# Weights of an attention and expert-choice kernel stored in DRAM block by block, in the order of their transfers

## Chip, cores and metric

The kernel runs on the 8 cores of one Trainium2 chip. Each core works on one of the eight sequences (256 tokens of 128 features) with the same program and its own copy of the weights, and no core waits for another. The metric is the device time in microseconds of the slowest core. It takes in what lies around the instructions of the profile.

## What is computed

From the reference, cut to what matters (per sequence x of 256 x 128, in float32):

```
xn = layernorm(x)
q, k, v = xn @ Wq.T, xn @ Wk.T, xn @ Wv.T          # 8 heads of 128
q, k = rms_norm(q) * gain, rms_norm(k)
attn = softmax(mask(q k^T / sqrt(128)))            # inside chunks of 64 tokens
state = state * gamma + k^T v                      # carried from chunk to chunk, gamma from Wg and bg
y = (attn v + q state) @ Wo.T
probs = softmax(xn @ gate_w)                       # 8 experts
g, m = top_k(probs.T, 64)                          # each expert takes 64 of the 256 tokens
h = gelu(xn[m] @ w1[e]) @ w2[e]                    # 128 -> 512 -> 128
out = x + y + scatter_add(m, g * h)
```

## The kernel before

The program is written out by hand engine by engine. Each engine counts its steps in a semaphore (`pe_step`, `act_step`, `dve_step`, `pool_step`), and the others wait for a named step. Nothing but these waits sets the order between engines.

All transfers are issued by SyncE, on one queue, in the order of its program: `xs` (the sequence and the small gate weights, 140.5 KB), then the first four heads' query weights in two halves of 128 KB (semaphores `load_q0[0]`, `load_q0[1]`), the first four heads' key weights (`load_qk[0][1]`, called k0 below), the last four heads' query weights (`load_qk[1][0]`, q1) and key weights (`load_qk[1][1]`, k1), and then value and output weights of both groups of four heads (`load_vo`), 256 KB each. SyncE then waits for ScalarE's step `cpT`, writes the expert probabilities to DRAM, reads them back to all partitions, and issues four transfers of 512 KB for `w1` and four for `w2` (two experts each).

Every weight tensor in DRAM has 128 rows, one for each SBUF partition. A row of `wq_T`, `wk_T`, `wv` and `wo_T` holds all 8 heads (4 KB), and a row of `w1` and `w2` all 8 experts (16 KB). A transfer takes a part of each row: 2 KB of 4 KB for four heads (1 KB in the two first ones), 4 KB of 16 KB for two experts. In SBUF the part goes to one partition.

Who uses them, in the order that the prediction speaks of:

- TensorE projects the first group's queries (`project_half`, L340) and keys (`project`, L336), multiplies value by output weights (`value_weights`, L350), projects the second group with split operands (`project_split`, L345), and then turns the first group's normalised queries (step `T00q`, `turn`, L356), for which VectorE's `n00q` (L740) must be done.
- ScalarE waits for q1 (`act.wait_ge(load_qk[1][0], 16)`) to copy it into its high part (`wh1q`, L635), does the same with k1 (`wh1k`, L637), and only then, since it works in order, squares the first group's projections (L585, L580). VectorE sums those squares (L736) and scales the heads (L740).
- The w1 and w2 blocks are read by `up` (L430) and `down` (L437) on TensorE.

Of the kernel before, what the change touches and what calls it, by code (L numbers as in the profile page):

```python
# [15 lines left out]
def norm_attention_and_expert_choice_ffn_kernel(  # L16
    nc: bass.Bass,
    xs: bass.AP,
    wq_T: bass.AP,
    wk_T: bass.AP,  # L20
    wv: bass.AP,
    wo_T: bass.AP,
    w1: bass.AP,
    w2: bass.AP,
    out: bass.AP,
    probs_dram: bass.AP,
):
# [6 lines left out]
    ACT = mybir.ActivationFunctionType  # L34
    AX = mybir.AxisListType

    P, H, D = wv.shape
    E, F = w1.shape[1:]
    HT = (xs.shape[1] - (H + E + H + 1)) // D
    T = HT * P  # L40
    FT = F // P
    C = 64
    G = 4
    NG = H // G
    GW = G * P
    K = 2 * T // E
    NB = E * K // P
# [5 lines left out]
    ROOT = math.sqrt(P)  # L53
    assert P == D == 128 and HT == 2 and NG == 2 and T == 4 * C and PE_ == 2 and E == H

# [29 lines left out]
    with ExitStack() as ctx:  # L85
        def sb(name, shape, dt=fp32):
            return ctx.enter_context(nc.sbuf_tensor(name, shape, dt))

        def sem(name):
            return ctx.enter_context(nc.semaphore(name))  # L90
# [8 lines left out]
        wqk_in = sb("wqk_in", [P, 2, H * P])  # L99
        wqk_hl = sb("wqk_hl", [P, 2, 2, H * P], fp32r)  # L100
        wv_in = sb("wv_in", [P, H, D])
        wo_in = sb("wo_in", [P, H, D])
        w1_in = sb("w1_in", [P, E, F])
        w2_in = sb("w2_in", [P, E, FT, D])
# [4 lines left out]
        whole = sb("whole", [P, P], bf16)  # L109
        causal = sb("causal", [P, C])  # L110
        causal_b = sb("causal_b", [P, G * HT, C], bf16)
        tie = sb("tie", [P, HT, T])
# [44 lines left out]

        sq = sb("sq", [P, NG, HT, 2 * G, P])
        junk = sb("junk", [P, NG, HT, 2 * G, P], bf16)
        ahead = sb("ahead", [P, HT, E, T], bf16)  # L160
        ssq = sb("ssq", [P, NG, HT, 2 * G])
        lms = sb("lms", [P, NG, HT, 2 * G])
# [10 lines left out]
        sinv = sb("sinv", [P, NG, G * HT])  # L173
        ex = sb("ex", [P, NG, G * HT, C])
        attn = sb("attn", [P, NG, G * HT, C])
        AT = sb("AT", [P, NG, G, 3, P])
# [10 lines left out]
        load_vo = [[sem(f"load_w{w}{g}") for w in "vo"] for g in range(NG)]  # L187
        load_qk = [[sem(f"load_w{w}{g}") for w in "qk"] for g in range(NG)]
        load_q0 = [sem(f"load_wq0_{half}") for half in range(2)]
        load_1 = [sem(f"load_w1_{i}") for i in range(NB)]  # L190
        load_2 = [sem(f"load_w2_{i}") for i in range(NB)]
# [24 lines left out]
        DB = [bank[4], bank[1]]  # L216
        EB = [bank[2][:, 0:G * C], bank[3][:, 0:G * C]]
        ssum = [bank[2][:, G * C:G * C + G * HT], bank[3][:, G * C:G * C + G * HT]]
# [12 lines left out]
        @block.sync  # L231
        def _(sp):
            sp.dma_start(xs_in[:, :], xs).then_inc(load_x, 16)

            def load_values(g):
                heads = slice(g * G, (g + 1) * G)
                sp.dma_start(wv_in[:, heads, :], wv[:, heads, :]).then_inc(load_vo[g][0], 16)
                sp.dma_start(wo_in[:, heads, :], wo_T[:, heads, :]).then_inc(load_vo[g][1], 16)

            def load_queries_keys(g):  # L240
                for w, w_T in enumerate((wq_T, wk_T)):
                    sp.dma_start(wqk_in[:, w, g * GW:(g + 1) * GW], w_T[:, g * GW:(g + 1) * GW]).then_inc(load_qk[g][w], 16)

            for half in range(2):
                cols = slice(half * GW // 2, (half + 1) * GW // 2)
                sp.dma_start(wqk_in[:, 0, cols], wq_T[:, cols]).then_inc(load_q0[half], 16)
            sp.dma_start(wqk_in[:, 1, 0:GW], wk_T[:, 0:GW]).then_inc(load_qk[0][1], 16)
            load_queries_keys(1)
            load_values(0)
            load_values(1)  # L250

            sp.wait_ge(act_step, act_at["cpT"])
            sp.dma_start(probs_dram, probs_T[:, :]).then_inc(probs_out, 16)
            sp.wait_ge(probs_out, 16)
            for half in range(2):
                experts = slice(half * E // 2, (half + 1) * E // 2)
                sp.dma_start(probs_row[:, experts, :], probs_dram[experts, :].partition_broadcast(P)).then_inc(rows_in[half], 16)
            for i in range(NB):
                sp.dma_start(w1_in[:, 2 * i:2 * i + 2, :], w1[:, 2 * i:2 * i + 2, :]).then_inc(load_1[i], 16)
            for i in range(NB):  # L260
                sp.dma_start(w2_in[:, 2 * i:2 * i + 2, :, :], w2[:, 2 * i:2 * i + 2, :, :]).then_inc(load_2[i], 16)
            for t in range(HT):
                sp.wait_ge(dve_step, dve_at[f"out{t}"])
                sp.dma_start(out[:, t, :], res_out[:, t, :]).then_inc(stored, 16)
            sp.wait_ge(stored, 16 * HT)
# [745 lines left out]
```

## Time and profile before

| | |
|---|---|
| time before, median of 3 runs | 52.24 us (52.06 to 52.27) |
| span of the profiled execution, slowest core | 50.4 us |
| the other seven cores in it | 49.4 to 50.1 us |
| TensorE busy | 42.9 us, 85% |
| VectorE, ScalarE busy | 33.8 us, 31.6 us |
| granted TensorE clock, all cores | 1.000 |
| read from and written to HBM by the core | 7.48 MB, 0.14 MB |
| share of the chain that ended last: PE, DMA | 55%, 14% |

The span runs from the first to the last instruction of a core. The page gives no device time of that one execution; the median of the timed runs stands 1.8 us above its span, and that difference is taken for what lies around it. The page and the views without a core named are those of core 3, the slowest. The busy share says how long an engine worked, not whether its work sets the end; that is read from the chain and the waits.

### The profile page before, as it was taken

What the parts mean: (1) busy time and instruction counts of PE and PEld (TensorE: products, weight loads), DVE (VectorE), ACT (ScalarE), POOL (GpSimd) and SP (SyncE); (2) the same over time, 40 slices, a digit from 0 to 9 for tenths busy, and PEclk for the clock granted to TensorE, in tenths of its full rate; (3) what the DMA queues carried; (4) which work ended last, traced back from release to release, by engine and by line L of the source; (5) the groups of instructions that cost most, each with busy time, mean ns of one, the idle gap of its engine ahead of it and who ended that gap; (6) DMA issues with size and microseconds to landing.
All of it is one profiled execution on the core that took longest, in us unless ns stands there. A gap on an engine that the chain in (4) does not pass through costs nothing.

```text
span 50.4 us, 1305 instructions; the slowest of 8 cores (49.4 to 50.4 us)
## 1 busy us (share of the span) xinstructions
PE 42.9 (85%) x484; PEld 34.5 (69%) x484; DVE 33.8 (67%) x108; ACT 31.6 (63%) x109; POOL 10.7 (21%) x40
## 2 busy tenths in 40 slices
PE   0005999999999999999999699999999999999910
PEld 0002977647584658588993199996999999899900
DVE  0065785064999999999898999993992005294820
ACT  4604240199989998989699956779956572542000
POOL 3608778788871000000000000000000000000000
PEclk9999999999999999999999999999999999999999
DMA  0569899962000479999999899997100000000011
GB/s 0 122 205 68 150 194 319 382 259 80 2 7 0 52 140 156 293 380 293 319 325 302 247 299 289 361 377 319 49 0 0 13 0 0 0 0 13 0 51 53
DMA packets 3190, 7.71 MB, mean 153 GB/s; under 512 B 360, under 2 KB 1008, under 8 KB 3184
## 3 DMA queue, kind: packets, MB, share of 16 engines
q1 hardware_dynamic: 3184, 7.62, 53.2%
q8 instruction: 4, 0.07, 0.5%
q14 instruction: 2, 0.02, 0.1%
HBM read 7.48 MB, written 0.14 MB: 151 GB/s over the span
## 4 chain that ended last, share of the span: by engine, by line
PE 55%; DMA 14%; ACT 13%; DVE 8%; SPq 3%; issue 1%
DMA wqk_in<-wq_T 14%; PE bank L396 11%; PE bank L430 8%; PE bank L437 7%; PE bank L356 7%; PE bank L370 4%; ACT ex L611 4%; PE bank L361 4%; DVE ssq L736 4%; PE bank L379 2%; ACT kT L590 2%; ACT junk L585 2%; PE bank L390 2%; PE bank L444 2%; PE bank L385 2%; PE bank L350 2%
## 5 line engine op out<-in xcount | busy, mean ns | idle before, releaser
L761 DVE SCALAR_TENSOR_TENSOR ahead<-probs_row,probs,tie 128x256 bf16<-128x256 f32 x16 | 6.7, 477 | 0.0
L396 PE MATMUL bank<-vS,AT 128*128 128x128 f32 x48 | 6.2, 278 | 0.0
L396 PEld LDWEIGHTS bank<-vS,AT 128*128 128x128 f32 x48 | 5.7, 192 | 0.1
L740 DVE TENSOR_TENSOR qk<-bank,rn 128x512 f32<-128x512 f32 x8 | 5.0, 682 | 0.0
L356 PE MATMUL bank<-ident,qk 128*128 128x128 f32 x32 | 4.7, 280 | 0.2 <-DVE qk L740 0.2
L356 PEld LDWEIGHTS bank<-ident,qk 128*128 128x128 f32 x32 | 3.5, 141 | 1.7 <-DVE qk L740 1.6
L611 ACT ACTIVATE ex<-bank,neg_max 128x64 f32<-128x64 f32 x16 | 4.4, 372 | 0.4 <-DVE neg_max L766 0.4
L361 PE MATMUL bank<-wvo,xT 128*128 128x512 f32 x8 | 4.0, 606 | 0.0
L430 PE MATMUL bank<-picked,w_in 128*64 128x64 f32 x128 | 4.0, 223 | 0.0
L450 PE MATMUL bank<-ident,xc 128*128 128x128 f32 x1 | 0.5, 473 | 3.9 <-DVE xc L801 3.9
L430 PEld LDWEIGHTS bank<-picked,w_in 128*64 128x64 f32 x128 | 3.8, 138 | 0.0
L340 PE MATMUL bank<-wqk_in,xT 128*128 128x256 f32 x8 | 3.8, 652 | 0.0
L611 ACT ACTIVATION_READ_ACCUMULATOR ex<-bank,neg_max 128x1 f32 x16 | 3.7, 237 | 0.0
L437 PE MATMUL bank<-w_in,sq 128*64 128x128 f32 x64 | 3.7, 273 | 0.0
L736 DVE TENSOR_REDUCE ssq<-sq 128x4 f32<-128x512 f32 x5 | 3.1, 678 | 0.7 <-ACT sq L580 0.7
L437 PEld LDWEIGHTS bank<-w_in,sq 128*64 128x64 f32 x64 | 3.5, 137 | 0.0
L616 ACT ACTIVATE sq<-bank 128x512 f32<-128x512 f32 x4 | 2.4, 598 | 1.6 <-PE bank L430 1.6
L345 PE MATMUL bank<-wqk_hl,xT_hl 128*128 128x512 f32 x12 | 3.3, 411 | 0.1
L585 ACT ACTIVATE junk<-bank 128x128 bf16<-128x128 f32 x12 | 3.1, 277 | 0.0
L340 PEld LDWEIGHTS bank<-wqk_in,xT 128*128 128x128 f32 x8 | 2.6, 336 | 0.5
L595 ACT ACTIVATE vS<-bank,rstd 128x512 f32<-128x512 f32 x4 | 2.8, 770 | 0.2 <-PE bank L361 0.2
L590 ACT ACTIVATE qT<-bank,gain_c 128x512 f32<-128x512 f32 x4 | 2.9, 723 | 0.0
(165 smaller groups left out, 90.4 us busy)
## 6 DMA issues: line engine op xcount, KB each, us to landing
w_in<-w SPq DMA_DIRECT2D x8, 512.0 KB, 13.0
probs_row<-probs_dram SPq DMA_DIRECT2D x2, 512.0 KB, 6.8
wqk_in<-wk_T SPq DMA_DIRECT2D x2, 256.0 KB, 6.5
wv_in<-wv SPq DMA_DIRECT2D x2, 256.0 KB, 7.8
wo_in<-wo_T SPq DMA_DIRECT2D x2, 256.0 KB, 7.7
wqk_in<-wq_T SPq DMA_DIRECT2D x2, 128.0 KB, 2.5
wqk_in<-wq_T SPq DMA_DIRECT2D x1, 256.0 KB, 7.3
xs_in<-xs SPq DMA_DIRECT2D x1, 140.5 KB, 2.2
```

The lines of the kernel that those rows point to most:

```text
L340: return pe.matmul(PJ[0][t]["q"][:, cols], xT[:, t * P:(t + 1) * P], wqk_in[:, 0, cols], start=True, stop=True)
L356: mm = pe.transpose(TB[g][t][w][:, h * P:(h + 1) * P], qk[:, g, t, "qk".index(w), h * P:(h + 1) * P], ident[:, :])
L361: return pe.matmul(V_B[t][g][:, :], xT[:, t * P:(t + 1) * P], wvo[:, g * GW:(g + 1) * GW], start=True, stop=True)
L396: mm = pe.matmul(OB[dst], AT[:, g, h, blk, :], vS[:, src, g * G + h, :], start=(first and h == 0), stop=(last and h == G - 1))
L430: mm = pe.matmul(UPB[i][rows, f * P + j * K:f * P + (j + 1) * K], w1_in[:, e, o:o + C], picked[:, e * K:(e + 1) * K], start=True, stop=Tru ...
L437: mm = pe.matmul(YB[i][j * K:(j + 1) * K, :], hid_T[:, i, f, j * K:(j + 1) * K], w2_in[:, 2 * i + j, f, :], start=(f == 0), stop=(f == FT ...
L585: ins = act.activation(junk[:, g, t, c + h, :], PJ[g][t][w][:, h * P:(h + 1) * P], ACT.Square, accum_out=ssq[:, g, t, c + h:c + h + 1])
L590: return act.activation((qT if w == "q" else kT)[:, g, :, t * P:(t + 1) * P], TB[g][t][w][:, :].rearrange("p (h t) -> p h t", h=G), ACT.Co ...
L611: ins = act.activation(ex[:, g, n, :], DB[g][:, n * C:(n + 1) * C], ACT.Exp, bias=neg_max[:, g, n:n + 1], accum_out=ssum[g][:, n:n + 1])
L736: return dve.reduce_sum(ssq[:, g, t, cols], sq[:, g, t, cols, :], AX.X)
L740: return dve.tensor_tensor(qk[:, g, t, w, :].rearrange("p (h d) -> p h d", h=G), PJ[g][t][name][:, :].rearrange("p (h d) -> p h d", h=G), ...
L761: return dve.scalar_tensor_tensor(out=ahead[:, t, e, :], in0=probs_row[:, e, :], scalar=probs[:, t, e:e + 1], in1=tie[:, t, :], op0=ALU.su ...
```

## The change

The same bytes go to the same places in SBUF by the same transfers, in the same order and with the same semaphores and waits. What differs is where they lie in DRAM. The host stacks the pieces so that each transfer's 128 rows follow each other without a gap: `wq0` holds the two halves of the first group's query weights (rows of 1 KB), `wa` the seven other attention blocks in the order k0, q1, k1, v0, o0, v1, o1 (rows of 2 KB), and `w12` the four blocks of w1 and the four of w2 (rows of 4 KB). Six weight tensors become three. The instructions of TensorE, VectorE, ScalarE and GpSimd stand in the same order with the same shapes.

```diff
-                sp.dma_start(wv_in[:, heads, :], wv[:, heads, :]).then_inc(load_vo[g][0], 16)
-                sp.dma_start(wo_in[:, heads, :], wo_T[:, heads, :]).then_inc(load_vo[g][1], 16)
-
-            def load_queries_keys(g):
-                for w, w_T in enumerate((wq_T, wk_T)):
-                    sp.dma_start(wqk_in[:, w, g * GW:(g + 1) * GW], w_T[:, g * GW:(g + 1) * GW]).then_inc(load_qk[g][w], 16)
+                for n, (w_in, loaded) in enumerate(zip((wv_in, wo_in), load_vo[g])):
+                    sp.dma_start(w_in[:, heads, :].rearrange("p h d -> p (h d)"), wa[3 + 2 * g + n, :, :]).then_inc(loaded, 16)
+
+            def load_weights(n, g, w):
+                sp.dma_start(wqk_in[:, w, g * GW:(g + 1) * GW], wa[n, :, :]).then_inc(load_qk[g][w], 16)
 
             for half in range(2):
                 cols = slice(half * GW // 2, (half + 1) * GW // 2)
-                sp.dma_start(wqk_in[:, 0, cols], wq_T[:, cols]).then_inc(load_q0[half], 16)
-            sp.dma_start(wqk_in[:, 1, 0:GW], wk_T[:, 0:GW]).then_inc(load_qk[0][1], 16)
-            load_queries_keys(1)
+                sp.dma_start(wqk_in[:, 0, cols], wq0[half, :, :]).then_inc(load_q0[half], 16)
+            load_weights(0, 0, 1)
+            load_weights(1, 1, 0)
+            load_weights(2, 1, 1)
             load_values(0)
             load_values(1)
...
             for i in range(NB):
-                sp.dma_start(w1_in[:, 2 * i:2 * i + 2, :], w1[:, 2 * i:2 * i + 2, :]).then_inc(load_1[i], 16)
+                sp.dma_start(w1_in[:, 2 * i:2 * i + 2, :].rearrange("p e f -> p (e f)"), w12[i, :, :]).then_inc(load_1[i], 16)
             for i in range(NB):
-                sp.dma_start(w2_in[:, 2 * i:2 * i + 2, :, :], w2[:, 2 * i:2 * i + 2, :, :]).then_inc(load_2[i], 16)
+                sp.dma_start(w2_in[:, 2 * i:2 * i + 2, :, :].rearrange("p e f d -> p (e f d)"), w12[NB + i, :, :]).then_inc(load_2[i], 16)
...
     shared = {
-        "wq_T": np.asarray(L0_attn_Wq).T,
-        "wk_T": np.asarray(L0_attn_Wk).T,
-        "wv": np.asarray(L0_attn_Wv).reshape(H, P, D).transpose(1, 0, 2),
-        "wo_T": np.asarray(L0_attn_Wo).reshape(D, H, P).transpose(2, 1, 0),
-        "w1": np.asarray(L0_ffn_w1).transpose(1, 0, 2),
-        "w2": np.asarray(L0_ffn_w2).reshape(E, F // P, P, D).transpose(2, 0, 1, 3),
+        "wq0": np.stack([wq_T[:, 0:GW // 2], wq_T[:, GW // 2:GW]]),
+        "wa": np.stack([wk_T[:, 0:GW], wq_T[:, GW:], wk_T[:, GW:], wv[:, 0:GW], wo_T[:, 0:GW], wv[:, GW:], wo_T[:, GW:]]),
+        "w12": np.stack([w[:, i * 2 * F:(i + 1) * 2 * F] for w in (w1, w2) for i in range(E // 2)]),
     }
```

## Rows read from the trace of the kernel before

**Rows 1.** The page: span, TensorE, GB/s in 40 slices, packets by size.

```profile
span 50.4 us, 1305 instructions; the slowest of 8 cores (49.4 to 50.4 us)
...
PE 42.9 (85%) x484; PEld 34.5 (69%) x484; DVE 33.8 (67%) x108; ACT 31.6 (63%) x109; POOL 10.7 (21%) x40
...
GB/s 0 122 205 68 150 194 319 382 259 80 2 7 0 52 140 156 293 380 293 319 325 302 247 299 289 361 377 319 49 0 0 13 0 0 0 0 13 0 51 53
DMA packets 3190, 7.71 MB, mean 153 GB/s; under 512 B 360, under 2 KB 1008, under 8 KB 3184
```

**Rows 2.** Span and granted clock of core 6.

```profile
core 6: 50.1 us, clock 1.000
```

**Rows 3.** Chain that ended last on core 3: start us, us, what.

```profile
2.59 7.29 DMA wqk_in<-wq_T
...
9.90 0.63 ACT wqk_hl L635
...
16.50 1.25 PE bank L356 x8
```

**Rows 4.** Core 3 by stretch: engines' busy us, PEclk, DMA share, GB/s.

```profile
4.00:5.00 1.00, 0.63 (x2) 0.30 (x2) 0.41 (x3) 0.52 (x3) 0.89 (x2) 1.00 0.88 61
5.00:6.00 1.00, 0.90 (x5) 0.93 (x5) 0.78 (x3) 0.30 (x2) 0.73 (x3) 1.00 0.86 141
...
9.00:10.00 1.00, 1.00 (x3) 0.67 (x2) 0.00 (x0) 0.10 (x1) 0.71 (x4) 1.00 1.03 385
```

**Rows 5.** The same chain on core 6: start us, us, what.

```profile
0.75 2.93 DMA xs_in<-xs
...
6.82 3.60 PE bank L340 x8
10.42 2.02 PE bank L336 x4
...
16.49 0.99 PE bank L356 x8
```

**Rows 6.** The same chain on core 0.

```profile
0.75 2.16 DMA xs_in<-xs
...
9.65 2.23 PE bank L336 x4
...
15.94 0.97 PE bank L356 x8
```

**Rows 7.** ScalarE's timeline on core 1, with its wait before L635.

```profile
9.40 0.63 ACT L635 ACTIVATE wqk_hl<-wqk_in 128x512 fp32r<-128x512 f32 x1 [1.90 <-DMA wqk_in<-wq_T]
```

**Rows 8.** The same instruction on core 0.

```profile
8.24 0.63 ACT L635 ACTIVATE wqk_hl<-wqk_in 128x512 fp32r<-128x512 f32 x1 [0.83 <-DMA wqk_in<-wq_T]
```

**Rows 9.** DMA issues of core 3: KB each, median us from issue to landing.

```profile
wv_in<-wv SPq DMA_DIRECT2D x2, 256.0 KB, 7.8
```

**Rows 10.** Core 3, line L261 (w2's four transfers): issue starts, landing.

```profile
L261 SPq DMA_DIRECT2D w_in<-w x4: 440/590/782, 19.2 to 21.3; - x4
...
DMA to landing us min/median/max: 13.5/14.4/15.2
```

**Rows 11.** Core 3, line L259 (w1's four transfers).

```profile
L259 SPq DMA_DIRECT2D w_in<-w x4: 429/720/1072, 16.1 to 18.7; - x4
...
DMA to landing us min/median/max: 9.0/11.2/12.4
```

**Rows 12.** Core 3, readers of the tile w_in: matmul durations ns, first and last start.

```profile
L430 PE MATMUL bank<-picked,w_in x128: 222/222/270, 36.2 to 40.0; 128*64 128x64 f32 x128
...
L437 PE MATMUL bank<-w_in,sq x64: 272/273/275, 40.0 to 43.4; 128*64 128x128 f32 x64
```

**Rows 13.** TensorE's timeline on core 3: start us, us, line.

```profile
9.50 2.37 PE L336 MATMUL bank<-wqk_in,xT 128*128 128x512 f32 x4
```

**Rows 14.** Core 3, line L247, which issues k0.

```profile
L247 SPq DMA_DIRECT2D wqk_in<-wk_T x1: 429/429/429, 2.1 to 2.1; - x1
...
DMA to landing us min/median/max: 5.6/5.6/5.6
```

More of the change, by code:

```diff
@@ L18, in norm_attention_and_expert_choice_ffn_kernel @@
     xs: bass.AP,
[L19 to L24, printed above, removed]
+    wq0: bass.AP,
+    wa: bass.AP,
+    w12: bass.AP,
     out: bass.AP,
@@ L35, in norm_attention_and_expert_choice_ffn_kernel @@
     AX = mybir.AxisListType
-    P, H, D = wv.shape
-    E, F = w1.shape[1:]
+    P, G, C = xs.shape[0], 4, 64
+    D = P
+    H = wa.shape[2] // D * 2
+    F = wa.shape[2]
+    E = w12.shape[0] * w12.shape[2] // (2 * F)
     HT = (xs.shape[1] - (H + E + H + 1)) // D
@@ L41, in norm_attention_and_expert_choice_ffn_kernel @@
     FT = F // P
-    C = 64
-    G = 4
     NG = H // G
@@ L991 @@
                             np.broadcast_to(gain.reshape(1, 1), (P, 1))], axis=1)
-    shared = {
-        "wq_T": np.asarray(L0_attn_Wq).T,
-        "wk_T": np.asarray(L0_attn_Wk).T,
-        "wv": np.asarray(L0_attn_Wv).reshape(H, P, D).transpose(1, 0, 2),
-        "wo_T": np.asarray(L0_attn_Wo).reshape(D, H, P).transpose(2, 1, 0),
-        "w1": np.asarray(L0_ffn_w1).transpose(1, 0, 2),
-        "w2": np.asarray(L0_ffn_w2).reshape(E, F // P, P, D).transpose(2, 0, 1, 3),
+    GW = H * P // 2
+    wq_T, wk_T = np.asarray(L0_attn_Wq).T, np.asarray(L0_attn_Wk).T
+    wv = np.asarray(L0_attn_Wv).reshape(H, P, D).transpose(1, 0, 2).reshape(P, H * D)
+    wo_T = np.asarray(L0_attn_Wo).reshape(D, H, P).transpose(2, 1, 0).reshape(P, H * D)
+    w1 = np.asarray(L0_ffn_w1).transpose(1, 0, 2).reshape(P, E * F)
+    w2 = np.asarray(L0_ffn_w2).reshape(E, F // P, P, D).transpose(2, 0, 1, 3).reshape(P, E * F)
+    shared = {
+        "wq0": np.stack([wq_T[:, 0:GW // 2], wq_T[:, GW // 2:GW]]),
+        "wa": np.stack([wk_T[:, 0:GW], wq_T[:, GW:], wk_T[:, GW:], wv[:, 0:GW], wo_T[:, 0:GW], wv[:, GW:], wo_T[:, GW:]]),
+        "w12": np.stack([w[:, i * 2 * F:(i + 1) * 2 * F] for w in (w1, w2) for i in range(E // 2)]),
     }
```

## The prediction, on record before the changed kernel ran

> **What bounds the kernel now.** I first read the page. TensorE is busy for 85% of a 50.4 us span, and the data rate is very uneven: in the slices of 1.26 us it goes 122, 205, 68, 150, 194 GB/s and then 319, 382, before it falls off for three slices, when the attention weights are in [rows 1]. So TensorE carries most of the time, and the first six microseconds are poor in data. The reader should then look at the cores one by one, since the metric is the slowest of eight: core 3 takes 50.4 us, core 6 50.1 us, the fastest 49.4 us, with the granted clock at 1.000 on core 6 as on core 3 [rows 1, 2, 4]. The program is the same on all of them, so the 1.0 us between them comes from when data arrives.
>
> The chain of the slowest core says which data. On core 3 it runs through the transfer q1 (issued at 2.59 us, in use 7.29 us later), ScalarE's copy of it at 9.90, the squares that stand behind that copy, VectorE's sums and scaling, and TensorE's first turn (L356) at 16.50 us [rows 3]. On core 6 the same chain doesn't meet q1 at all: it begins with xs, which took 2.93 us instead of the 2.16 us of core 0, and from there TensorE works without a gap through L340 and L336 to the turn at 16.49 us [rows 5, 6]. Core 0 has the same form and turns at 15.94 us.
>
> That gives two rules for the start of the turn, which I call T:
>
> - by q1: on core 3, T = 16.50 = 9.90 + 6.60, counted from the start of L635.
> - by xs and TensorE: on core 0, T = 15.94, with L336 ending at 9.65 + 2.23 = 11.88, thus 4.06 us behind that end. On core 6 L336 ends at 10.42 + 2.02 = 12.44, and T is 4.05 us behind it.
>
> T is the later of the two. Core 1 checks it: L635 starts at 9.40 there [rows 7], which gives T = 16.0 by q1, 0.5 us before core 3's. On core 0 it starts at 8.24 [rows 8], which gives 14.84, 1.1 us before its actual T: q1 has 1.1 us of room there. Behind T the cores are alike: 50.4 - 16.50 = 33.9 us on core 3, 50.1 - 16.49 = 33.6 us on core 6. Nothing that this change touches has an effect there but the w1 and w2 blocks, which come below.
>
> **The change part by part.**
>
> *Instructions and waits.* Every engine keeps its instructions, shapes and order, and the transfers keep theirs. Cost 0, nothing is moved past anything.
>
> *Number and size of packets.* The rows keep their sizes: 1 KB in two transfers, 2 KB in seven, 4 KB in eight. Each goes to another SBUF partition, so a longer run in DRAM doesn't make a longer run at the destination. The trace before has 3190 packets, nearly all under 8 KB [rows 1], although the source of one of the transfers before, the probabilities read back to 128 partitions, is a block that lies together in DRAM. I expect the same count and bytes, thus 0 us.
> The Trainium skill, page "DMA: Bandwidth & Descriptors", section "Rules for kernel authors", says that the shape of the SBUF tile fixes the descriptors when the program is built. By it a gapless source saves no descriptor here, and the sum stays 0; that the trace's packets have the size of the rows agrees.
>
> *How fast HBM delivers a row.* This is the one thing that can change, and the trace before shows no gapless reading of weights, so I bound it from both sides. The old layout does not hold the rate down by itself: core 3 moves 385 GB/s from 9 to 10 us, reading 2 KB out of each 4 KB, but only 61 GB/s from 4 to 5 us, and 141 GB/s from 5 to 6 us, with the same kind of rows and the DMA engines busy for 0.88 of the time in the first of them [rows 4]. The gap to 385 is not in the pitch of the rows but in something that passes: few packets that take very long while the first large blocks arrive. Whether rows that lie together shorten that is not shown.
> Upper bound of the gain: the slow stretch goes altogether. From 4 to 6 us the core would then move 2 x 385 = 770 KB instead of 61 + 141 = 202 KB, and the missing 568 KB are 1.5 us at 385 GB/s, by which q1 would arrive earlier. On core 3 that leaves T at the other rule: L336 ends there at 9.50 + 2.37 = 11.87 us [rows 13], so T = 15.93, a gain of 0.57 us on that core. But core 6 stands at 50.1 us by xs, whose layout is untouched. The slowest core thus goes from 50.4 to 50.1 us: 0.3 us, 0.6%. If in addition no core has xs late, the slowest would be near 49.8 (15.93 + 33.9): 0.6 us.
> Bound of the loss: q1 arrives later, and on core 3 each microsecond costs a full one. The nearest rows for a slow block are k0's 5.6 us and v's 7.8 us to landing on the same core, 2.2 us apart [rows 9, 14]; I allow the dense rows to add about half of that, 1 us, to q1, thus 1.0 us on core 3, and 0 on core 0, whose room is 1.1 us.
> The value I take is 0, since the row with the highest rate has the old pitch: 385 GB/s shows no tax for it, and the stretch that is slow is slow with the same pitch.
> The same page, section "Latency and other measured facts", reports that row pitches which are large powers of two cost bandwidth, from 512 KiB up, and advises padding or gapless tiles. The pitches removed here are 4 KB and 16 KB, far below the ones it lists; by that rule the change gives nothing. The 385 GB/s at a pitch of 4 KB agrees.
>
> *The first halves and k0.* `wq0` is read in rows of 1 KB that now touch. TensorE begins L340 at 6.82 us on core 6 right behind its own earlier work, and L336 right behind L340, so neither q0 nor k0 is waited for on the cores shown [rows 5]. On core 3, too, the chain names q1 and no other block. A gain there is hidden by TensorE; a loss would show only once k0 lands behind 9.5 us, where L336 begins [rows 13]; it is issued at 2.1 and takes 5.6 us, thus lands at 7.7 [rows 14].
>
> *v, o, and the w blocks.* The last of w1's four transfers is issued at 18.7 us, and none of the four takes over 12.4 us, so all are there by 31.1; TensorE first reads one at 36.2 us [rows 11, 12]. The last of w2's is issued at 21.3 and takes at most 15.2 us, thus 36.5, and `down` starts at 40.0 us [rows 10, 12]. The cover is 5.1 and 3.5 us. A faster stream gains 0; a slower one costs only if the 4 MB take 3.5 us more than the 20 us they have now. Nothing waits for the end of the stream before that, since SyncE has no later transfer until the output.
>
> *What becomes late next.* If q1 comes early, ScalarE does L635 and L637 while TensorE still projects, and then waits for TensorE; SyncE's write of the probabilities moves up with `cpT`, and so do the w blocks. TensorE stays the bound, and its clock is at 1.000 in every stretch read [rows 4], so nothing is given back there.
>
> *Sum.* 50.4 + 0 = 50.4 us of span. The runs' median is 52.24, 1.8 us above this span, so 52.2 us.
>
> **The rivals.**
>
> *Dense rows are served faster* (a row's neighbours lie in the same DRAM page, or the slow start is made of scattered first accesses). For it: the slow stretch from 4 to 6 us with busy engines. Against it: 385 GB/s with the old pitch. It gives 52.24 - 0.3 = 51.9 us while some core has xs late, and 51.6 at best. It decides as soon as q1 comes 0.3 us earlier on the slowest core.
>
> *Dense rows collide* (slower side). The 16 DMA engines start on rows that are now half as far apart (a quarter in w1 and w2), so they may ask the same part of HBM at once. Its place is the block q1, its price 1 us for 1 us beyond the 9.9 us of core 3, and beyond some 9.3 us on a core like core 0. It would also add up if each block were a first touch: before, q1 reads rows whose first halves were read by q0 just before, and k1 the same for k0; now every block is new ground. Against it: v and o were new ground before too, and their packets, which follow those of q1 and k1 on the queue (v takes 7.8 us to land [rows 9]), lie in the stretch with 385 GB/s [rows 4]. With q1 0.5 to 1 us later it gives 52.7 to 53.2 us.
>
> *The scatter decides*: another core gets xs or q1 late in other runs. It gives between 51.8 and 52.6 us whatever the layout does.
>
> **How the numbers follow.** No effect on q1: 0.42. Faster service, 51.6 to 51.95 us: 0.30. Collision or first touch, 52.5 to 53.2: 0.18. Scatter on top: 0.10, of which 0.04 falls faster, 0.02 the same and 0.04 slower. A change of 0.5%, 0.26 us here, is about what a measurement of this kernel can tell from none. So faster 0.34, same 0.44, slower 0.22. The likeliest case alone gives 52.0 to 52.5 us. The range to hold 8 in 10 reaches down over most of the faster case, to 51.7, and up over the smaller losses, to 52.75 us.
>
> **What would show it.** Right: packets again 3190, q1 landing 7 to 9.9 us into the span with the worst core near 9.5, a low rate between 3.8 and 6.3 us, T by q1 or by xs as now, and 33.6 to 33.9 us behind T. Wrong on the fast side: 300 GB/s or more from 4 to 6 us and ScalarE's L635 without a wait on all cores. Wrong on the slow side: q1 over 10 us on some core, or a wait of L430 for a w block. Also wrong would be a gain behind T, which I exclude.

## The result, and the profile after

The first set gave 53.14 us (53.02 to 53.77, 4 runs) against 52.26 us before (52.06 to 52.29, 4 runs), a ratio of 1.020 (1.015 to 1.025). The forecast was 52.2 us, within 51.7 to 52.75. The pair was measured in three further sets, each on a chip of its own that ran both kernels:

| set | changed: median, range, runs | before: median, range, runs | ratio (95% interval) |
|---|---|---|---|
| 1 | 53.14, 53.02 to 53.77, 4 | 52.26, 52.06 to 52.29, 4 | 1.020 (1.015 to 1.025) |
| 2 | 52.31, 52.07 to 53.52, 7 | 53.04, 52.62 to 53.68, 11 | 0.985 (0.979 to 0.990) |
| 3 | 52.36, 52.07 to 53.32, 12 | 52.53, 51.94 to 53.14, 29 | 0.997 (0.993 to 1.001) |
| 4 | 52.55, 51.85 to 53.73, 12 | 52.65, 52.03 to 53.91, 35 | 0.994 (0.990 to 0.998) |

So the 2% did not repeat, and its sign changed. Medians and ranges here take in every run; a ratio leaves out the slow runs (those with a lower granted clock on the cores of one die, and those over 1.5% above the fastest), and with them most runs in which one core alone was late at full clock (26 of 37 for the kernel before and its twin). These are the subject of this study, so late cores are counted over all runs, among the cores at full clock; *late* means a span over 50.7 us.

The profile after, first set, slowest core (6). The page, and the spans of four cores:

```profile
span 51.0 us, 1305 instructions; the slowest of 8 cores (49.1 to 51.0 us)
...
GB/s 0 127 119 189 207 173 151 270 226 202 92 2 4 29 196 138 247 398 385 324 295 292 276 247 366 376 395 180 3 0 0 13 0 0 0 0 13 0 51 52
DMA packets 3190, 7.71 MB, mean 151 GB/s; under 512 B 360, under 2 KB 1008, under 8 KB 3184
```

```profile
core 1: 49.1 us, clock 1.000
core 2: 49.2 us, clock 1.000
...
core 6: 51.0 us, clock 1.000
core 7: 49.3 us, clock 1.000
```

Packets and bytes are those of before [rows 1]. Four of the eight cores are at 49.3 us or less, where the fastest before was at 49.4; the slowest is 0.6 us above the slowest of before. The other three runs of this set had a core at 51.2 or 51.3 us. The chain of core 6, start us, us, what (line numbers are 2 lower than before: L633 was L635, L354 was L356):

```profile
2.60 7.93 DMA wqk_in<-wa
...
10.55 0.63 ACT wqk_hl L633
...
16.48 0.61 DVE qk L738
...
17.14 1.26 PE bank L354 x8
```

It is the chain of [rows 3] with q1 later: the copy starts at 10.55 instead of 9.90 us, and the turn at 17.14 instead of 16.50. The rule of the prediction gives 10.55 + 6.60 = 17.15. The other rule holds too: on core 1, L334 (L336 before) ends at 9.55 + 1.72 = 11.27 us, which with 4.06 gives 15.33, and the turn is at 15.34.

```profile
9.55 1.72 PE bank L334 x4
...
15.34 1.09 PE bank L354 x8
```

Behind the turn core 6 takes 51.0 - 17.14 = 33.9 us, as core 3 did before. The w blocks kept their cover: the last of w1's, issued at 19.2, took at most 12.0 us, thus was there by 31.2, and `up` starts at 36.9 us:

```profile
L257 SPq DMA_DIRECT2D w_in<-w x4: 432/760/1081, 16.7 to 19.2; - x4
...
DMA to landing us min/median/max: 8.9/10.6/12.0
```

```profile
L428 PE MATMUL bank<-picked,w_in x128: 221/222/270, 36.9 to 40.6; 128*64 128x64 f32 x128
```

Why q1 was late shows in core 6 by stretch; behind PEclk stand DMA share and GB/s:

```profile
7.00:8.00 1.00, 1.00 (x4) 0.82 (x3) 0.81 (x7) 0.56 (x3) 0.74 (x5) 1.00 0.53 145
8.00:9.00 1.00, 1.00 (x3) 0.78 (x3) 0.67 (x3) 0.00 (x0) 0.88 (x3) 1.00 0.53 166
...
11.00:12.00 1.00, 1.00 (x3) 0.38 (x3) 0.79 (x2) 1.00 (x5) 0.88 (x3) 1.00 0.52 203
12.00:13.00 1.00, 1.00 (x12) 0.66 (x11) 0.51 (x1) 1.00 (x8) 0.83 (x3) 1.00 0.52 201
```

and on core 2, which ended at 49.2 us:

```profile
6.00:7.00 1.00, 1.00 (x4) 0.82 (x5) 0.78 (x6) 0.10 (x1) 0.75 (x4) 1.00 1.08 326
7.00:8.00 1.00, 1.00 (x4) 0.82 (x3) 0.67 (x5) 0.97 (x4) 0.80 (x4) 1.00 1.01 311
```

Core 6 has a share of about half for several us. The trace's records of q1's semaphore, 16 for each transfer, say what that is (us from the span's start; I read each as one of the 16 DMA engines having landed its part):

```
changed, core 6: 6.38 6.53 6.58 6.86 6.99 7.05 7.09 7.34 | 10.41 10.43 10.44 10.47 10.48 10.50 10.51 10.53
changed, core 2: all between 6.46 and 7.34
before,  core 3: 7.12 7.38 7.52 7.56 7.57 7.58 7.76 7.80 8.30 8.47 8.57 9.05 9.22 9.24 9.37 9.87
```

Eight engines of core 6 landed their part by 7.34 us, the other eight came 3 us later within 0.12 us of each other. Before, the engines straggle one by one. The packets' records fit: on core 6 they show 8 packets open at 7.0, 7.5, 8.0, 8.5 and 9.0 us, and 18 at 10.0. On core 3 of this profile, where q1's two groups lie 1.65 us apart, they show what the late eight do: eight packets of 2 KB that start between 6.00 and 6.26 us take 2.39 to 2.68 us each. So there each late engine stands on a single packet. On core 6 no such packets are recorded, and why a packet takes so long the trace does not say.

In this profile four cores were faster than any before, and one was slower; the metric takes the slowest. A single profile on each side does not say whether the layout did either.

### The profile page after: what moved, and what is told of

It reads as the page before. It is cut to its first block, busy times and chain, and to the rows that moved or that the text cites. A ratio compares the mean times of both kernels' runs of the same rounds, so it can differ in the third digit from the quotient of the medians.

```text
span 51.0 us, 1305 instructions; the slowest of 8 cores (49.1 to 51.0 us)
## 1 busy us (share of the span) xinstructions
PE 43.1 (85%) x484; PEld 34.6 (68%) x484; DVE 33.7 (66%) x108; ACT 31.5 (62%) x109; POOL 10.7 (21%) x40
## 2 busy tenths in 40 slices
DMA packets 3190, 7.71 MB, mean 151 GB/s; under 512 B 360, under 2 KB 1008, under 8 KB 3184
## 4 chain that ended last, share of the span: by engine, by line
PE 54%; DMA 16%; ACT 13%; DVE 8%; SPq 3%; issue 1%
DMA wqk_in<-wa 16%; PE bank L394 11%; PE bank L428 8%; PE bank L435 7%; PE bank L354 6%; PE bank L368 4%; ACT ex L609 4%; PE bank L359 4%; DVE ssq L734 4%; PE bank L377 2%; ACT kT L588 2%; ACT junk L583 2%; PE bank L388 2%; PE bank L442 2%; PE bank L383 2%; PE bank L348 2%
## 5 line engine op out<-in xcount | busy, mean ns | idle before, releaser
L354 PE MATMUL bank<-ident,qk 128*128 128x128 f32 x32 | 4.7, 280 | 0.2 <-DVE qk L738 0.2
L354 PEld LDWEIGHTS bank<-ident,qk 128*128 128x128 f32 x32 | 3.5, 140 | 1.7 <-DVE qk L738 1.6
L428 PE MATMUL bank<-picked,w_in 128*64 128x64 f32 x128 | 4.0, 223 | 0.0
L428 PEld LDWEIGHTS bank<-picked,w_in 128*64 128x64 f32 x128 | 3.8, 138 | 0.0
```

The costliest lines, as they stand in the source:

```text
L354: mm = pe.transpose(TB[g][t][w][:, h * P:(h + 1) * P], qk[:, g, t, "qk".index(w), h * P:(h + 1) * P], ident[:, :])
L428: mm = pe.matmul(UPB[i][rows, f * P + j * K:f * P + (j + 1) * K], w1_in[:, e, o:o + C], picked[:, e * K:(e + 1) * K], start=True, stop=Tru ...
```

## The experiments

Theory at the start: gapless attention blocks make a group of engines collide, and one late q1 sets the time. Rivals: the w blocks or the placement of the tensors; first touch; mere scatter. Intervals are of 95%. A *group of eight* is a gap of over 1 us between the 8th and the 9th of a transfer's 16 landings; where nothing else is said it is looked for in the seven blocks of 256 KB.

**Halves of the change.** Only w1 and w2 in blocks:

```diff
-    for i in range(NB): sp.dma_start(w1_in[...], w1[:, 2 * i:2 * i + 2, :])   # and w2
+    for i in range(NB): sp.dma_start(w1_in[...], w12[i, :, :])                # and w12[NB + i]
```

> The kernel before with only the w1 and w2 blocks stored without gaps (one tensor, rows of 4 KB). The changed kernel's slowest core lost its time through q1, whose last DMA engines landed 8 at a time some 3 us behind the others, before any w block was issued. Theory A (the gapless attention blocks cost the time, w blocks have their cover): 52.1 to 52.4 us, ratio 1.00. Rival B (the placement of the tensors in DRAM or the big w tensor is what matters, whatever the attention blocks do): about 53.1 us, ratio 1.02.

Measured 52.53 us beside 52.41, ratio 1.004 (0.999 to 1.009). The w blocks alone do not give 2%.

Only the attention weights in blocks (`wq0`, `wa` as in the change; w1 and w2 as before):

> The changed kernel with w1 and w2 stored as before; only the attention weights lie without gaps. Theory A: the whole loss is here, 52.9 to 53.4 us, with at least one core of most runs at a span over 50.8 us and q1 landing at 10 us or later on it. Rival B: as before, 52.2 us.

Measured 52.35 us, 1.002 (0.997 to 1.007): no 2% either, against the theory's number. But its profile had the group of eight, core 2 with q1 landing at 10.1 us behind a gap of 2.43 us after the 8th engine, and with eight packets of 2.62 to 3.42 us.

Only `wq0` gapless, the seven other blocks as before:

> The kernel before with only the two first query halves stored without gaps (rows of 1 KB that touch). Theory A1 (a block whose engines start too near each other in DRAM collides when it is the first one): part or all of the loss, 52.5 to 53.1 us. Theory A2 (each 256 KB block collides by itself or is new ground, k0 and q1 above all): 52.2 us, and q1 lands as before.

Measured 52.10 us, 0.998 (0.993 to 1.002). No group of eight in the 256 KB blocks. But there is one in the gapless block itself: the second half of the first group's query weights has it on three cores, with gaps of 1.26, 1.26 and 1.47 us. On core 6 its landings are

```
3.55 3.60 3.62 3.64 3.65 3.65 3.66 3.67 | 5.14 5.16 5.22 5.25 5.38 5.41 5.42 5.43
```

Nothing had to wait for it: these cores took 49.4 to 49.9 us.

**First touch against distance.** Blocks of their own, each row padded:

```diff
-        "wa": np.stack([wk_T[:, 0:GW], ...]),
+        "wa": np.stack([np.concatenate([w, np.zeros((P, 1024 - GW), w.dtype)], axis=1) for w in (wk_T[:, 0:GW], ...)]),
-    wa[n, :, :]
+    wa[n, :, 0:GW]                                  # wq0 likewise, to 1024 columns
```

> The changed kernel with its attention blocks still in tensors of their own and one after the other, but each row padded to a pitch of 4 KB, the pitch of before. Every block is new ground, as in the changed kernel, and the engines start as far apart as before. Theory first touch (q1 and k1 lost rows that q0 and k0 had touched before): as slow as the changed kernel, 53.1 us, or slower, since the blocks cover twice the addresses. Theory distance (engines that start near each other collide): as before, 52.2 us.

Measured 52.74 us in all runs, 1.003 (0.997 to 1.009). No group of eight, so new ground alone doesn't make it. But 4 of its 73 cores at full clock were late, as large a share as elsewhere: with a pitch of 4 KB the late cores stay. That every late core is late by q1 is not shown. The slowest core of this profile, core 4 at 50.7 us, had q1 by 8.8 us and was set by xs, whose layout no kernel here changes:

```profile
0.75 2.99 DMA xs_in<-xs
...
16.91 1.18 PE bank L354 x8
```

**Does the loss repeat?** The changed kernel unedited, timed again:

> The changed kernel itself, timed once more beside the kernel before on one chip, since its two halves (w blocks alone, attention blocks alone) each came out within 0.4% of before. If the loss is a property of the layout: ratio 1.015 to 1.02 again, and in the profile one or two cores with 8 of the 16 DMA engines behind on q1. If it was mostly the scatter of a few runs: ratio within 1.005, spans of the slowest core near 50.3 us.

Measured: set 2 of the table, ratio 0.985. Neither expectation held: the kernel before was the slow one here. The changed kernel's profile had three late cores at full clock. Core 4, at 51.2 us, had the group of eight:

```profile
10.71 0.63 ACT L633 ACTIVATE wqk_hl<-wqk_in 128x512 fp32r<-128x512 f32 x1 [3.02 <-DMA wqk_in<-wa]
```

```profile
17.30 1.25 PE bank L354 x8
```

10.71 + 6.60 = 17.31: the rule again. The two others were late without a group of eight:

```profile
core 1: 51.0 us, clock 1.000
...
core 3: 51.0 us, clock 1.000
```

The last landings of their q1, us:

```
core 1: ... 7.96 8.02 8.04 | 10.47 10.49 10.51
core 3: ... 7.08 7.13 7.16 | 10.44
```

Three engines are late on core 1 (three packets of 3.18 to 3.32 us), one on core 3. One engine's wait of 3 us costs as much as eight engines', since q1 is complete only with the last. So the group of eight is one form of a late q1 and not the only one.

**q1 ahead of k0**, layout of before:

```diff
-            sp.dma_start(wqk_in[:, 1, 0:GW], wk_T[:, 0:GW]).then_inc(load_qk[0][1], 16)
-            load_queries_keys(1)
+            load_heads(1, 0)      # q1
+            load_heads(0, 1)      # k0
+            load_heads(1, 1)      # k1
```

> The kernel before with one edit in SyncE's order: q1 is issued ahead of k0. Theory (q1 is what the slowest core waits for, k0 has about 1.8 us of room): q1 lands about 0.6 us earlier on every core and k0 as much later, the slowest core comes down to the other rule, 51.8 to 52.1 us, ratio 0.990 to 0.997. Rival (xs and TensorE's own work set the slowest core as often as q1): no change, 52.3 us.

Measured 52.56 us against that set's 53.04, 0.989 (0.983 to 0.994), but with 53.09 and 53.79 among its 6 runs. It won in a set in which the kernel before was unusually slow.

**A pitch that is no power of two.** As the 4 KB pitch above, with 576 columns (2304 bytes) and 320 in `wq0` (1280 bytes):

> One look. The changed kernel with each row of the attention blocks followed by 256 bytes of padding (pitch 2304 bytes, 1280 bytes in the first halves). Theory distance (engines that start at an exact power of two from each other and near meet at the same part of HBM): no core in which 8 engines fall behind together, as with a pitch of 4 KB. Rival (any near rows do it): again a gap of over 1 us behind the 8th of the 16 landings of v or o on several cores.

One execution: 52.41 us, no group of eight, q1 on all cores by 8.93 us.

**Only k0, q1 and k1 gapless** (a tensor `wa` of three blocks):

> One look. The kernel before with k0, q1 and k1 alone stored without gaps; q0, v, o and the w blocks as before. If the dense blocks that are loaded first cause the group of 8 late engines: the gap behind the 8th landing is there on k1, v or o on some cores. If it takes the whole row of seven blocks: no such gap, landings spread evenly as before.

One execution: 52.34 us, no group of eight, q1 between 7.9 and 9.6 us. Eight cores without one are weak evidence: the changed kernel's third and fourth profile had one on a single core each. Whether it takes all seven blocks stays open.

**Nulls.** The kernel before as its own rival, and with its six tensors declared in reverse order:

> The kernel before against itself, as if it were a changed one, to see what ratio no change at all can give. Two sets of runs so far put the changed kernel at 1.020 and at 0.985 of before, and the kernel before itself at 52.3 us on one chip and at 53.0 us on another. Theory scatter (late single cores decide the run, any two sets differ): a ratio off 1 by 0.5% or more is possible. Theory layout (the sets differ because the two kernels do): within 0.3% of 1.

> The kernel before with its six weight tensors declared in the reverse order: every row and pitch is the same, only the addresses of the tensors change. Theory placement (which addresses the loads meet decides, not the gaps between rows): a ratio off 1 by as much as the changed kernel showed, 1 to 2%, in either direction. Theory gaps: as before, within 0.5%.

Measured 0.999 (0.994 to 1.003) and 1.003 (0.998 to 1.007). Neither a repeat of the same kernel nor the tensors' order gave 1% in this set.

**The changed kernel, third and fourth set:**

> The changed kernel a third time. Theory layout times chip (the sign belongs to the chip on which the set runs): the ratio is again off 1 by 1% or more, of whichever sign, while the twin is not. Theory scatter: it lies anywhere from 0.985 to 1.02 with the twin off 1 too. Theory no effect: both within 0.5%.

> The changed kernel in a fourth set. Theory one distribution with a tail: most runs between 52.0 and 52.6 us, one in four at 52.9 us or more because a single core has q1 late, ratio of the medians 0.99 to 1.005. Theory slower on some chips: most runs at 53 us or more in some set, this one or another.

Measured: sets 3 and 4. Over all four sets 12 of its 35 runs reached 52.9 us or more; outside the first set 8 of 31. That fits "one distribution with a tail" better than a loss of 2%, but four of four in the first set would then be a draw of about 0.4% ((8/31)^4), and the kernel before had 8 of 11 in set 2.

**q1 first with the changed layout, and with `wq0` alone gapless** (same reordering). In between stands `wq0` alone gapless without the reordering:

> The changed kernel with q1 issued ahead of k0. If the group of 8 late engines strikes at 7 to 10 us whatever is in flight, q1 (landing near 7 us) now escapes it more often and k0, needed at 9.5 us, takes it: 0.2 to 0.5 us under the changed kernel of the same set. If the gapless blocks land no later than before on the whole: equal to the changed kernel.

> The kernel before with only the two first halves without gaps, timed again (52.1 us beside 52.4 us before in its first set, an interval that held 1). If it is a real gain: 0.993 to 0.998 again. If scatter: within 0.3% of 1.

> The same with q1 issued ahead of k0. Theory (q1 late is what makes the slowest core, and k0 has room): 51.8 to 52.1 us, ratio 0.990 to 0.995, no core over 50.6 us. Rival (k0 late on one core costs TensorE what q1 late cost before): as e15, with a few runs at 53 us or more.

Measured: the changed layout with q1 first 52.45 us with 6 runs from 51.80 to 54.42, the interval of the ratio 0.981 to 0.998 from its three low runs; `wq0` alone 52.37 us against 52.65, 0.995 (0.991 to 0.999), range up to 53.92; with q1 first 52.70 us, 0.998 (0.994 to 1.002), range to 53.69. The rival of the last expectation holds. In that kernel's profile core 5 had q1 by 7.7 us, and TensorE and ScalarE waited for the key weights instead:

```profile
ACT wqk_hl L639 <- DMA wqk_in<-wk_T: 2.2, 1, 2.2
...
PEld bank L338 <- DMA wqk_in<-wk_T: 0.9, 1, 0.9
```

Moving a transfer ahead hands the late engines to the next one.

**The pitch timed, and the pad without the blocks:**

> The changed kernel with rows padded by 256 bytes, timed. Theory distance: no core over 50.9 us in the span of any run, all runs between 52.0 and 52.8 us. Rival (late cores are drawn the same way in every layout): the same share of runs over 52.9 us as the changed kernel of this set.

Measured: 12 runs from 51.99 to 52.48 us, median 52.20, against 52.65 (52.03 to 53.91, 35 runs), ratio 0.995 (0.992 to 0.997). In the same set the changed kernel's 12 runs went from 51.85 to 53.73. The spans of its profile lie close, from 49.3 to 50.0 us:

```profile
core 1: 50.0 us, clock 1.000
...
core 6: 49.3 us, clock 1.000
core 7: 49.9 us, clock 1.000
```

```profile
8.78 0.63 ACT L633 ACTIVATE wqk_hl<-wqk_in 128x512 fp32r<-128x512 f32 x1 [1.28 <-DMA wqk_in<-wa]
```

That is core 3, the one with the latest q1. (`wq0` has its pad too, and w1 and w2 stay gapless.) Then the four attention tensors of before, heads side by side, padded by 64 columns to a pitch of 4352 bytes, and the pitch of 2304 again:

```diff
-        "wq_T": np.asarray(L0_attn_Wq).T,                # wk_T, wv, wo_T likewise
+        "wq_T": padded(np.asarray(L0_attn_Wq).T),        # 64 zero columns behind each row
```

> The kernel before with its four attention tensors padded by 256 bytes per row. Theory power of two (a pitch that is an exact power of two sends the engines' rows to the same part of HBM from time to time): runs as close together as with 2304 bytes, 52.0 to 52.5 us, none over 52.9, ratio 0.992 to 0.997. Rival (the pad helps only rows that lie near): spread like the kernel before, up to 53.3 us, ratio 1.00.

> The blocks at a pitch of 2304 bytes once more, in a new set. If the absence of late cores is a property: no span over 50.7 us in any run, 52.1 to 52.3 us median. If the last set was lucky: one run in five at 52.9 us or more, as for the kernel before.

In this set 39 of 50 runs had a core with a granted clock under 0.999, in all three kernels, and the times resolve nothing: medians of 52.89 and 52.66 us against 53.17, ratios 0.995 (0.983 to 1.007) and 1.000 (0.993 to 1.006). The expectations of no run over 52.9 us and of a median of 52.1 to 52.3 us were thus not met; that of no late core at full clock was. Counted over every run of every set, cores with a granted clock of 0.999 or more:

| layout | cores | over 50.7 us | latest span | standard deviation |
|---|---|---|---|---|
| before and its twin, all sets | 1072 | 44 (4.1%) | 52.1 us | 0.46 us |
| changed, four sets | 277 | 16 (5.8%) | 51.8 us | 0.52 us |
| own blocks, pitch 4096 | 73 | 4 (5.5%) | 51.2 us | 0.41 us |
| the other edits without a pad | 611 | 15 (2.5%) | 52.5 us | 0.43 us |
| own blocks, pitch 2304 | 179 | 0 | 50.5 us | 0.27 us |
| as before, pitch 4352 | 80 | 0 | 50.4 us | 0.27 us |

At the rate of all layouts without a pad (79 of 2033), the 259 cores of the last two rows should have shown 10 late ones. A zero in one kernel means little, as `wq0` alone gapless had 0 of 76 in its first set and 3 of 91 in its second. The zero of the padded ones comes almost wholly from two chips, each with its own comparison: 0 of 95 where the four kernels without a pad had 23 of 553, and 0 of 156 where the kernel before had 7 of 144. In the four profiles of padded kernels q1 is there by 8.93 us on all 32 cores; in each of the others in which q1 keeps its place its latest is 9.2 to 10.7 us.

So the late cores went away with a pitch that is no power of two, and rows that lie nearer or farther apart at a power of two (2 KB, 4 KB) did not do it. That is shown by counts; by what way a pad helps is not. A pad also moves every block to another address, and of that only the reversed order of the tensors was tried.

## Why the prediction was wrong

- *What bounds the kernel, and the two rules for T.* Held: T by q1 within 0.01 us on the late cores (17.14, 17.30), T by xs and TensorE within 0.01 on core 1 (15.34), and 33.9 us behind it.
- *Instructions, packets, w blocks, cover.* Held: the same 3190 packets, L428 without a wait for its blocks.
- *How fast HBM delivers a row: the value 0 for q1, and with it the 0 in the sum.* This is the step that failed. The forecast carried the q1 of one execution, 9.87 us on core 3, over to the slowest core of the changed kernel. In the first set's profile q1 landed at 10.53 us on core 6 and moved T by 0.64 us and the span by 0.6. The sum's other term, 1.8 us for what lies around the span, was too small as well: 53.02 - 51.0 = 2.0 us for this execution, and no run on record is under 1.86. The sign "q1 over 10 us on some core" came true.
- *The bound of the loss.* As a number it held: beyond core 3's 9.87 us q1 came at most 0.8 us later, at 10.69. Its reasoning did not. I took half of the 2.2 us between k0 and v on one core, as if a whole block got slower. In the profiles of the changed kernel some engines, one, three or eight, come 2 to 3 us behind the others, and this can strike a core whose q1 would be there by 7.3 us. The 1.1 us of room that core 0 had covers it no longer.
- *The low rate between 3.8 and 6.3 us.* It was not there on core 6: the page has 189 and 207 GB/s in these slices, and the low ones, 173 and 151, behind them. The slow stretch is thus not tied to the start of the load.
- *The value 0 as a median over sets.* The changed kernel's medians of 52.31, 52.36 and 52.55 us in the sets 2 to 4 lie in the range, with ratios of 0.985 to 0.997. That the ratios are under 1 says little of the layout, since late cores drop out of them. More of the changed kernel's cores were at 49.3 us or less (21%, against 11% before).
- *The rival "scatter decides".* It had the right place and the wrong size: I let it reach 52.6 us at a chance of 0.10. Runs of the kernel before itself go from 51.77 to 53.68 us with every core at full clock. Three runs within 0.2 us had looked like a small spread, and the range up to 52.75 us was too narrow for it.
- *The rival "dense rows collide".* Its place and its price came out (q1 0.5 to 1 us later, 52.7 to 53.2 us). A group of eight was seen with gapless rows alone: in the 256 KB blocks on 15 of 48 profiled cores with all seven gapless and on 0 of 112 in all other kernels, the pitch of 4 KB included; of the packets that start from 4.5 to 12 us those of over 2.1 us stand only in the former (27 on four cores). But a late group is not the same as a late core: only 2 of the 15 were late, and rows 4 KB apart are as often late as rows 2 KB apart. That engines ask the same part of HBM was not tested, nor was either reason given for faster service.
- *The rule on power-of-two row pitches.* The Trainium skill, page "DMA: Bandwidth & Descriptors", section "Latency and other measured facts", reports the loss for pitches from 512 KiB up and recommends a pad of a few KiB or gapless tiles, noting that 192 B did not help there. I concluded that 4 KB was out of its reach. In the runs here the gapless blocks had 16 of 277 cores late and 256 bytes of pad at 2 and 4 KB none of 259; the measurement decides. What is lost here is not the mean rate but now and then the landing of some engines.

What stays open: whether the layout had any part in the 2% of set 1. Late cores were 5.8% of the changed kernel's and 4.1% of before's, which these counts do not tell apart, but mere scatter gives four late runs of four only once in 200 or so, and set 2 had eight of eleven for the other kernel. Something that lasts over a set (the chip, or where the loader puts the tensors) may shift the odds; reversing the tensors did not show it. Which engines stall, and in what they collide if they do, the trace doesn't name. w1 and w2 were not padded.

## What to carry to other kernels

When the metric is the slowest of several cores, look at the distribution of every core over many runs before costing a change: here one core in 25 was late, and 37 of 141 runs of the kernel before and its twin had one. A row pitch that is no power of two is worth a try before a gapless block (here 256 bytes of pad: no late core in 259, a ratio of 0.995 in one set and an interval that holds 1 in the other). Four runs per kernel do not resolve 1% in such a kernel, however narrow their interval looks.

## What the runs showed of the hardware

- Eight of the 16 DMA engines of a core can land their part of a transfer 3 us behind the other eight, with the rate at 145 GB/s from 7 to 8 us (first set, core 6), against 311 on core 2 at that time.
- On three cores the late eight each stood on one 2 KB packet: 2.39 to 2.68 us (first set, core 3), 2.62 to 3.42 us (attention blocks alone gapless, core 2), 2.69 to 2.98 us (changed kernel, fourth set, core 3). Three engines did the same on core 1 of the second set (3.18 to 3.32 us).
- With rows at a pitch of exactly 2048 bytes in seven blocks behind each other, a group of eight was there in some 256 KB block on 15 of 48 profiled cores; with three such blocks, or a pitch of 4096, 2304 or 4352 bytes, on none. The 128 KB block with rows that touch at 1024 bytes had it on three of eight cores in a kernel whose other blocks were as before.
- Cores at full clock with a span over 50.7 us: 79 of 2033 with pitches of powers of two, 0 of 259 with 256 bytes of pad.
- The time of a run lies 2.03 to 2.12 us above the span of its slowest core, averaged by set, and 1.86 to 2.57 us in single runs. The 1.8 us taken in the prediction was the median of the timed runs less the span of one profiled execution.
